# A decoder layer on one core: VectorE computes the softmax weights of 3 of 50 key tiles in three units, and all score groups have three banks

**Profile.** The page is one execution under the profiler, slowest core; times in us unless marked ns, Lnnn a source line. Parts: engine busy times, 40 slices in busy tenths (PEclk is TensorE's granted clock), DMA queues, the critical chain, the costliest instruction groups (busy, mean ns, idle before and its releaser), DMA issues.

```text
span 964.2 us, 15333 instructions
## 1 busy us (share of the span) xinstructions
PE 864.8 (90%) x6269; PEld 269.3 (28%) x6269; DVE 183.4 (19%) x498; ACT 853.4 (89%) x685; POOL 46.8 (5%) x104
## 2 busy tenths in 40 slices
PE   6977889998888888888889998999999999998897
PEld 3552222222111111111112232223222322223443
DVE  5765644321000000000002220101010001000432
ACT  5667987999999999999999998999999999998332
POOL 4000000000000000000000013000000000010300
PEclk9988999999999899999999998999999999999999
DMA  4252006511111111221111115232232221010120
GB/s 148 104 192 52 1 1 167 187 33 34 37 36 33 38 33 40 48 43 44 33 33 37 37 39 125 46 58 56 55 58 58 55 64 45 35 75 1 34 99 12
DMA packets 24808, 56.10 MB, mean 58 GB/s; under 512 B 6986, under 2 KB 12084, under 8 KB 24476
## 3 DMA queue, kind: packets, MB, share of 16 engines
q1 hardware_dynamic: 21276, 44.18, 18.3%
q0 software_dynamic: 3456, 10.88, 4.3%
HBM read 37.59 MB, written 9.59 MB: 49 GB/s over the span
## 4 chain that ended last, share of the span: by engine, by line
PE 40%; ACT 33%; issue 22%; DVE 3%; DMA 1%; another core or an unknown queue 0%; SPq 0%; ACTq 0%; DVEq 0%
ACT probs L828 33%; PE psum L1579 16%; PE psum L1543 9%; PE psum L1870 3%; PE psum L1878 3%; PE psum L1435 1%; PE psum L1475 1%; PE psum L1479 1%; PE psum L1695 1%; PE psum L1813 1%; DVE turned L1066 1%; PE psum L1575 1%; PE psum L1462 1%; PE psum L1681 0%; DMA ctx_region<-in_ctx 0%
## 5 line engine op out<-in xcount | busy, mean ns | idle before, releaser
L828 ACT ACTIVATE probs<-psum 128x1536 f32<-128x1536 f32 (+1 forms) x553 | 786.0, 1650 | 34.2 <-PE psum L1543 17.6
L1579 PE MATMUL psum<-probs,v_ctx 128*9 128x512 f32 x3200 | 422.6, 600 | 3.1 <-DVE turned L1066 2.3
L1543 PE MATMUL psum<-q_all,k_ring 32*128 32x512 f32 (+1 forms) x1792 | 280.2, 491 | 74.9 <-ACT probs L828 71.6
L1543 PEld LDWEIGHTS psum<-q_all,k_ring 32*128 32x128 f32 x1792 | 107.9, 184 | 471.0 <-ACT probs L828 429.0
L1066 DVE STREAM_TRANSPOSE turned<-psum 128x512 f32<-128x512 f32 x16 | 11.5, 717 | 347.2 <-PE psum L1575 332.2
L1579 PEld LDWEIGHTS psum<-probs,v_ctx 128*9 128x9 f32 x3200 | 47.6, 88 | 104.4 <-issue 97.6
L899 ACT ACTIVATE probs<-psum,b_sb 128x512 f32<-128x512 f32 x32 | 22.0, 687 | 37.1 <-PE psum L1870 34.0
L1579 PE MATMUL psum<-probs,v_self 128*9 128x512 f32 (+3 forms) x384 | 40.3, 518 | 1.8 <-DVE probs L1087 1.2
L705 POOL DMA_INDIRECT block_rows<-xn,slots x8 | 7.9, 986 | 561.4 <-DVE slots L1314 559.3
L1870 PE MATMUL psum<-xnT,w_region 128*128 128x512 f32 x64 | 34.3, 623 | 0.9 <-DVE xnT L1038 0.9
L1878 PE MATMUL psum<-probs,ctx_region 128*128 128x512 f32 x64 | 32.3, 592 | 0.0
(11 more groups left out here) (206 smaller groups left out, 393.8 us busy)
## 6 DMA issues: line engine op xcount, KB each, us to landing
k_ring<-kc_parts SPq DMA_DIRECT2D x256, 52.0 KB
k_ring<-kc_parts SPq DMA_DIRECT2D x256, 48.0 KB
kc_parts<-kparts_bc SPq DMA_DIRECT2D x8, 512.0 KB, 2.8
q_all<-w_region POOLq DMA_DIRECT2D x13, 256.0 KB, 4.7
q_all<-ctx_region POOLq DMA_DIRECT2D x13, 256.0 KB, 6.8
kc_parts<-probs SPq DMA_DIRECT2D x4, 512.0 KB, 3.0
w_region<-in_L_ffn_W SPq DMA_DIRECT2D x1, 2048.0 KB, 10.5
probs<-gate_rows SPq DMA_DIRECT2D x2, 1024.0 KB, 5.4
```

The source lines that it names most:

```text
L828: act.activation(probs[:, slot:slot + w, :], psum[:, at:at + w, :], ACT.Exp, scale=SC[ph]).then_inc(L[ph]["exp_done"], 1)
L1543: mm = pe.matmul(into[:, col:col + n_q], keys, q_all[rows, g, hf * HALF + q0:hf * HALF + q0 + n_q], start=True, stop=True)
L1579: mm = pe.matmul(into[:, q0:q0 + w], v_all[:, h, t, :], probs[:, place(ph, at)[1], col:col + w], start=first, stop=last)
```

**Timings so far.**

| what | value |
|---|---|
| time, median of 3 runs | 959.24 us (957.84 to 961.37) |
| the profiled execution: its own time, its span | 966.0 us, 964.2 us |
| TensorE (matmuls) busy | 864.8 us, 90% of the span |
| ScalarE busy | 853.4 us, 89% |
| VectorE busy | 183.4 us, 19% |
| score exponentials (line 828) | 553 instructions, 786.0 us |
| mean granted TensorE clock | 0.982 of full speed |

**Computes.**

```python
scale = D ** (-0.5)                                   # D = 8
q = (query @ Wq + bq).reshape(B, Nq, H, D).transpose(0, 2, 1, 3)
k = (key_value @ Wk + bk).reshape(B, Nkv, H, D).transpose(0, 2, 1, 3)
v = (key_value @ Wv + bv).reshape(B, Nkv, H, D).transpose(0, 2, 1, 3)
attn = jnp.einsum('bhqd,bhkd->bhqk', q, k) * scale    # 16 x 1024 x 6404 scores
attn = jnp.clip(attn, -CLAMP, CLAMP)
attn = jax.nn.softmax(attn, axis=-1)
x = jnp.einsum('bhqk,bhkd->bqhd', attn, v).reshape(B, Nq, Cq)
return x @ Wo + bo
```

**Patch.** In units two to four, key tiles 3, 15 and 40 leave the score groups. Their four lanes are scored one by one into the side bank, one lane in every fourth group, and VectorE computes the exponential in eight operations: it splits the score (now in units of ln 2, as the queries' weights are scaled beforehand) into an integer, whose power of two it builds in the exponent bits, and a rest, for which it evaluates a polynomial of degree five. The polynomial's leading factor is put into a scaled copy of the three tiles' values. TensorE sums the four lanes of such a tile eight groups after its last lane is scored. All groups of the cross-attention have three banks. VectorE's code for the second half's end moves into the branch of the fast path.

```diff
+VECTOR_TILES = (3, 15, 40)
+VECTOR_UNITS = (1, 2, 3)
...
             for t in range(KT):
+                if half * QUADS + g in VECTOR_UNITS and t in VECTOR_TILES:
+                    continue
...
-BESIDE = 198
-FIRST_BANKS = QUADS * KT * LANES
-BESIDE_AGAIN = 36 * 3
-CROSS_GROUPS, _ = score_groups(((BESIDE, (3, 3)), (FIRST_BANKS - BESIDE, (4, 3)), (BESIDE_AGAIN, (3, 3)),
-                                (len(PLANS[1][0]) - FIRST_BANKS - BESIDE_AGAIN, (3, 3))), NEXT_SLOT)
+CROSS_GROUPS, _ = score_groups(((len(PLANS[1][0]), (3, 3)),), NEXT_SLOT)
...
+VECTOR_LANES, VECTOR_SUMS = {}, {}
+for _unit in VECTOR_UNITS:
+    _half, _g = _unit // QUADS, _unit % QUADS
+    _before = unit_ends(1)[_unit - 1][3]
+    for _n, _t in enumerate(VECTOR_TILES):
+        for _r in range(LANES):
+            _at = -(-(_before - 2) // 4) * 4 + 4 * (LANES * _n + _r)
+            VECTOR_LANES[_at] = (_unit, _g, _half, _t, _r)
+        VECTOR_SUMS[_at + 8] = (_unit, _g, _half, _t)
...
+                def vector_lane(n, r):
+                    lane = n * LANES + r
+                    def step_of_lane(ins):
+                        steps[0] += 1
+                        ins.then_inc(s["vector_step"], 1)
+                        dve.wait_ge(s["vector_step"], steps[0])
+                    scores = bank(SIDE_BANK)
+                    dve.wait_ge(s["vector_ps"], lane + 1)
+                    step_of_lane(dve.tensor_scalar(vector_n, scores, ROUND, None, ALU.add))
+                    dve.scalar_tensor_tensor(vector_u, vector_n, ROUND, scores,
+                                             ALU.subtract, ALU.subtract).then_inc(s["vector_taken"], 1)
+                    dve.wait_ge(s["vector_taken"], lane + 1)
+                    step_of_lane(dve.tensor_scalar(vector_n.bitcast(I32), vector_n, 127.0 - ROUND, 2.0 ** 23, ALU.add, ALU.mult))
+                    if n >= 2:
+                        dve.wait_ge(s["vector_summed"], n - 1)
+                    weights = vector_p[n % 2][r]
+                    step_of_lane(dve.scalar_tensor_tensor(weights, vector_u, POWERS[4], vector_u, ALU.add, ALU.mult))
+                    for c in (3, 2, 1):
+                        step_of_lane(dve.scalar_tensor_tensor(weights, weights, POWERS[c], vector_u, ALU.add, ALU.mult))
+                    dve.scalar_tensor_tensor(weights, weights, POWERS[0], vector_n, ALU.add, ALU.mult)\
+                        .then_inc(s["vector_made"], 1)
+                    dve.wait_ge(s["vector_made"], lane + 1)
...
                 while n < len(ends):
+                    if ph == 1 and n in VECTOR_UNITS:
+                        for i in range(len(VECTOR_TILES)):
+                            for r in range(LANES):
+                                vector_lane(VECTOR_UNITS.index(n) * len(VECTOR_TILES) + i, r)
...
                     unit(n)
...
+            def vector_scores(at):
+                _, g, hf, t, r = VECTOR_LANES[at]
...
+                if lane:
+                    pe.wait_ge(s["vector_taken"], lane)
+                keys = slot * PIECE + (t - t0) * P
+                pe.matmul(bank(SIDE_BANK), k_ring[rows, keys:keys + P], q_all[rows, g, hf * HALF:(hf + 1) * HALF],
+                          start=True, stop=True).then_inc(s["vector_ps"], 1)
+            def vector_sums(at):
+                _, g, hf, t = VECTOR_SUMS[at]
+                n = sorted(VECTOR_SUMS).index(at)
+                pe.wait_ge(s["vector_made"], LANES * (n + 1))
+                for r in range(LANES):
+                    mm = pe.matmul(bank(OUT_BANK)[ROWS * r:ROWS * r + VC, :], vector_v[:, LANES * g + r, VECTOR_TILES.index(t), :],
+                                   vector_p[n % 2][r], start=False, stop=False)
+                mm.then_inc(s["vector_summed"], 1)
...
                     if group in beside:
                         beside[group]()
+                    if ph == 1 and group in VECTOR_SUMS:
+                        vector_sums(group)
+                    if ph == 1 and group in VECTOR_LANES:
+                        vector_scores(group)
```

More of the change, by code:

```diff
@@ L8 @@
+import math
 from contextlib import ExitStack
@@ L52 @@
 CROSS_SCALE = float(HD) ** -0.5
+LN2 = math.log(2.0)
+QUERY_SCALE = CROSS_SCALE / LN2
+ROUND = 1.5 * 2.0 ** 23
+LEAD = -0.0013276471992752258
+POWERS = (-753.2122192382812, 522.0867309570312, -180.93753051757812, 41.80864715576172, -7.287735462188721)
+VECTOR_TILES = (3, 15, 40)
+VECTOR_UNITS = (1, 2, 3)
 EPS = 1e-5
@@ L241 @@
     SUMMED_AT + n for n in (3, 12, 14, 16, 21, 27, 29))
-assert GROUPS[1][SUMMED_AT + 35][1] == 3
-B2_AT, COUNT_AT, TURN_AT, HIDDEN_AT = (SUMMED_AT + n for n in (33, 37, 57, 77))
+B2_AT, COUNT_AT, TURN_AT, HIDDEN_AT = (SUMMED_AT - SUMMED_AT % 4 + n for n in (36, 40, 60, 80))
 BLOCK_STEP, OUTPUT_STEP = 16, 8
+VECTOR_LANES, VECTOR_SUMS = {}, {}
[7 more added lines that the diff above has]
+        VECTOR_SUMS[_at + 8] = (_unit, _g, _half, _t)
+    assert _at + 8 < unit_ends(1)[_unit][3]
 assert all(HIDDEN_AT + n not in {batch_ready(1, m) for m in range(len(PLANS[1][1]))} for n in range(0, EARLY * BLOCK_STEP, OUTPUT_STEP))
@@ L270, in piece_scored @@
     return GROUP_OF[1][last] + 1
+for _at, (_, _g, _half, _t, _) in VECTOR_LANES.items():
+    assert _at + 2 < piece_scored(load_of(_half, _g, _t)) - 1
 def decoder_layer(nc, x, ctx, wqvk, wo_s, wq, bq, wk, bk, wv, bv, wo_x, bo, rw, rb, w1, b1, w2, b2, out):
@@ L344, in decoder_layer @@
             .rearrange("p (h q) -> p h q", h=NHALF)
+        blocks = kparts_bc[:, :, :, :].rearrange("p a i c -> p (a i c)").rearrange("p (j d) -> p j d", d=D)
+        v_space = v_self[:, :, :, :].rearrange("p h t v -> p (h t v)")
+        rest = v_space[:, 0:HALF]
+        w_space = w_quads[:, :, :, :, :, :].rearrange("p w g r j d -> p (w g r j d)")
+        vector_p = ([kparts_bc[:, n // 2, n % 2, :] for n in range(LANES)],
+                    [w_space[:, r * HALF:(r + 1) * HALF] for r in range(3)] + [v_space[:, 0:HALF]])
+        vector_n, vector_u = attnT[:, 0:HALF], attnT[:, HALF:2 * HALF]
+        vector_v = v_gen[:, :, :].rearrange("p t c -> p (t c)")[:, 0:H * len(VECTOR_TILES) * VC]\
+            .rearrange("p (h t c) -> p h t c", h=H, t=len(VECTOR_TILES))
         stats = sb("stats", [P, NBLK, 6])
@@ L359, in decoder_layer @@
         x_high, x_plain, x_low = kparts_bc[:, 0, 1, :], kparts_bc[:, 1, 0, :], kparts_bc[:, 1, 1, :]
-        blocks = kparts_bc[:, :, :, :].rearrange("p a i c -> p (a i c)").rearrange("p (j d) -> p j d", d=D)
-        v_space = v_self[:, :, :, :].rearrange("p h t v -> p (h t v)")
-        rest = v_space[:, 0:HALF]
         ones = sb("ones", [P, P])
@@ L436, in decoder_layer @@
             "sq_self norms_self sq_ctx norms_ctx sq_cross norms_cross cols_done colsT_ps bounded_made "
-            "block_ps block_done picked experts_made xs_cleared rows_moved weights0 weights1 weights2 weights3 "
+            "vector_ps vector_step vector_taken vector_made vector_summed block_ps block_done picked experts_made xs_cleared rows_moved weights0 weights1 weights2 weights3 "
             "pool_step kctx_stored0 kctx_stored1 kctx_stored2 ktail_made "
@@ L449, in decoder_layer @@
             "uniform stored heads " + ("", "nan_ps step")[ph]).split()} for ph in range(2)]
-        SC = [SELF_SCALE, CROSS_SCALE]
+        SC = [SELF_SCALE, LN2]
         N_CONSTS = 1 + 3 + 2 + 4 + BLOCKS + 1 + E
@@ L813, in _ @@
             act.wait_ge(s["wlate_loaded"], 16 * LATE)
-            quad_weights(2, wq_sb[:, :], Q_SIGNS, s["wcross_quads"])
+            quad_weights(2, wq_sb[:, :], [sign * QUERY_SCALE for sign in Q_SIGNS], s["wcross_quads"])
             def gap_exponentials(hf):
@@ L833, in exponentials @@
                             act.activation(ptail[:, hf * HALF:(hf + 1) * HALF], bank(SIDE_BANK), ACT.Exp,
-                                           scale=CROSS_SCALE).then_inc(s["tail_exp"], 1)
+                                           scale=LN2).then_inc(s["tail_exp"], 1)
                     if ph == 1 and g == GAP_AT:
@@ L1055, in signed_biases @@
                 dve.wait_ge(s["wlate_loaded"], 16 * LATE)
-                step(dve.tensor_scalar(bq_quads[:, :], bq_quads[:, :], q_sign[:, 0:1], None, ALU.mult), "dve_step")
+                step(dve.tensor_scalar(bq_quads[:, :], bq_quads[:, :], q_sign[:, 0:1], QUERY_SCALE, ALU.mult, ALU.mult), "dve_step")
             def normalise(ph, beside=None):
@@ L1094, in normalise @@
                             beside[group]()
+                steps, lanes_made = [0], [0]
+                def vector_lane(n, r):
[20 more added lines that the diff above has]
+                    dve.wait_ge(s["vector_made"], lane + 1)
+                if ph == 1:
+                    for i, t in enumerate(VECTOR_TILES):
+                        ins = dve.tensor_scalar(vector_v[:, :, i, :], v_ctx[:, :, t, :], LEAD, None, ALU.mult)
+                    step(ins)
                 while n < len(ends):
+                    if ph == 1 and n in VECTOR_UNITS:
```

(41 more changed lines are left out.)

**Forecast.** ScalarE was taken to bound the kernel where the change acts. From 959.2 us, 8.7 us less for the banks taken from ScalarE and 1.7 us more for VectorE's lateness gave 952.2 us, range 948 to 957.5 eight times in ten.

**Effect.** The kernel now needs 1.3% less time.

The changed kernel took 947.74 us (median of 4 runs, 945.66 to 950.52) against 960.31 us before in the same comparison; the ratio is 0.9871, 95% interval 0.9832 to 0.9910. It is faster by 12.6 us (8.6 to 16.1 by the interval). The forecast was 952.2 us with a range of 948.0 to 957.5, so the direction held and the time lies 0.3 us under the range.

The account below looks back on a forecast made before the run.

Parts of the forecast that it names:

- What bounds the stage: Between two closings of a unit, ScalarE bounds the kernel, busy 88.61 of 89.0 us; TensorE, busy 76.34, has room.
- The price of a group of three: In units two to four, 62.7 groups at 1.375 us take 86.2 us a unit, saving 2.9 us each, 8.7 in all.
- What a lane costs VectorE: A lane's eight operations on 128x512 take VectorE 5.5 to 5.8 us; lanes are scored 5.5 us apart.
- What VectorE's lateness costs: VectorE starts unit two some 6.5 us late and TensorE waits for finished weights; 1.7 us taken, between about 1 and 5.5.
- The strongest way to the other side: A lane of 6.3 us or more makes each unit wait 6 to 9 us for last weights: about 972 us; slower 0.07.

**Why the time fell by 12.6 us and not by 7.0.**

The words first. In units two to four, three of the eight units of cross-attention, the changed kernel gives VectorE three of 50 key tiles. A bank is 128 x 512 scores in PSUM, a group of three is one exponential of ScalarE over three banks, a lane is one bank of scores that VectorE turns into weights, and the end is what follows the last unit.

The main cause of the gain is the one that was forecast: ScalarE, which sets the pace in units two to four, exponentiates 36 banks fewer. The three units fell from 267.2 us (3 x 89.07, undisturbed) to 257.2 us. Of these 10.0 us the missing banks give 16.1 (the changed kernel took 271.0 us there with all tiles on ScalarE and 254.9 us with the three tiles left out), groups of three in place of four and three take back 3.8 (271.0 against 267.2), and VectorE's lanes take back 2.3 (257.2 against 254.9). Another 3.1 us came from the end, 73.8 in place of 76.9 us. Together these are 13.1 us, against 12.6 us in the medians (8.6 to 16.1 by the interval).

The two profiled executions are further apart, 964.2 against 942.5 us. The one of before held two disturbances, 4.4 us in units five to eight and 2.7 us in unit two, and it closed its first unit 1.5 us later (250.5 against 249.1 us), as far apart as two profiles of the changed kernel (249.1 and 251.5 us).

**What bounds the stage: right.** The prediction said that ScalarE bounds units two to four and that TensorE has room. After, ScalarE was busy 84.78 of 85.09 us in unit four and TensorE 79.91.

**The price of a group of three: the step that failed.** The prediction took 1.375 us from units five to eight of the kernel before (800 banks in threes, 366.8 us) and came to 258.6 us for 188 groups. With the three tiles left out these groups took 254.9 us, 1.356 us a group. The 366.8 us were not clean. In ten other profiles, of the changed kernel and of variants of both, the same stretch took 362.4 us. What made the difference stands in the trace of before, in the timeline of ScalarE and in the engines' stretches after it (busy us of TensorE's matmuls, its weight loads, VectorE, ScalarE and GpSimd, then the granted clock, the DMA engines' share and GB/s):

```profile
583.64 4.13 ACT L828 ACTIVATE probs<-psum 128x1536 f32<-128x1536 f32 x3 [2.13 <-remote]
```

```profile
582.00:584.00 2.00, 1.04 (x11) 0.11 (x8) 0.00 (x0) 0.36 (x1) 1.60 (x2) 1.00 0.21 72
...
586.00:588.00 2.00, 2.00 (x11) 0.29 (x3) 0.00 (x0) 1.77 (x2) 1.15 (x1) 0.50 0.08 16
588.00:590.00 2.00, 2.00 (x11) 0.13 (x8) 0.00 (x0) 1.45 (x1) 0.00 (x0) 0.50 0.88 256
```

ScalarE idled 2.13 us for something that the profile calls remote (another core or an unknown queue), TensorE ran dry, and was then granted 0.50 of its clock (1.2 GHz) for some 7 us, in which it could not feed ScalarE (1.45 us busy of 2). The prediction spread these 4.4 us over 267 groups and multiplied by 188, which is 3.1 us; by the clean 362.4 us the price is 1.359 us a group. The other 0.6 us are groups that cost a little less in units two to four (1.356 us). Together the price was 3.7 us of the miss. A sign of it was at hand: the profiled execution of before took 966.0 us where the median was 959.24.

**The moved code: not priced at all.** The prediction put nothing, and gave no reason, for VectorE's code for the end going into the branch of the fast path. With this move as the only change, the kernel before took 957.11 against 960.40 us (ratio 0.9962, 0.9943 to 0.9981); with the code put back alone, the changed kernel's end took 77.0 in place of 73.8 us. Behind the branch VectorE began 1.5 us later (2.83 us of waiting, where the projection ends the wait after 1.32), TensorE idled 1.47 us more and then ran its next matmuls at a granted clock of 0.69 (a mixture of 2.4 and 1.2 GHz) in that stretch. The wait of 2.83 us stood in the trace of before. The move was 3.1 us of the miss.

**What a lane costs VectorE: right.** Forecast 5.5 to 5.8 us, measured 5.54. It lay at the fast end, as the prediction supposed, because the operation with a single source in SBUF took 0.427 us, the seven others 0.69. The Trainium skill, page "VectorE: DVE Perf Modes", section "What auto-detection actually checks", gives a faster mode to an operation with a single source when source and destination are in SBUF and their outermost dimensions are even or equal. The trace agrees: 0.427 us with one source in SBUF, 0.691 us with one in PSUM.

**What VectorE's lateness costs: the size nearly right, the place wrong.** The prediction put 1.7 us on TensorE waiting for finished weights. The lanes cost 2.3 us, but no matmul of TensorE waited for finished weights (two weight loads did, 0.25 us each). It waited 7.5 us, in 14 places, to score a lane until VectorE had taken the lane before out of the side bank, the one bank that all lanes go through. That the size was near is luck. Once VectorE is late, four groups last one lane, 5.54 us, in place of 5.42 (4 x 1.356), until the lanes of the unit are through or VectorE has caught up. The three units took 1.8, 0.4 and 0.1 us longer than with the tiles left out. Three runs show it: with the first lane of each unit four groups later these waits were gone and the three units took 255.15 us; with one of a lane's eight operations taken out (4.81 us a lane) they took 255.41; with one done twice (6.26 us a lane) 280.98. Most of TensorE's waiting cost nothing: where it did not wait for VectorE it waited for ScalarE instead, 14.2 us with the later lanes against 8.1 us in the changed kernel. The bounds of this term held a slip as well: with a lane of 5.8 us the prediction's own figures give 4.6 us in unit two (6.5 + 12 x 5.8 us against 13 steps of 5.5 us), not 3.5.

**The strongest way to the other side: right in size, not in place.** The prediction said that a lane of 6.3 us would make the kernel slower than before, some 972 us, by waits for the last weights. With a lane of 6.26 us it took 968.83 us, but TensorE waited at the lanes' scores again, 24.3 us, and only 2.5 us for finished weights. So 0.7 us more in a lane, about an eighth of it, turn a gain of 12.6 us into a loss of 8.4 (968.83 against 960.40).

Put together: 3.7 us for the group's price and 3.1 for the moved code, less 0.6 for VectorE's waits, are 6.2 us. The gain was 5.6 us larger than forecast (12.6 against 7.0); the 0.6 us between are well inside the interval. The time itself missed the forecast by 4.5 us, as the kernel before took 960.31 us in this comparison and not the 959.24 from which the forecast counted.

Left open: whether the wait behind the branch is the fetch of its code (the instruction packets are there, their engine isn't named); what disturbed unit two of the profile before; and what the "remote" wait of ScalarE at 583 us was.

**What to carry to other kernels.**

Before a stretch gives a price, look at the granted clock and at the idle time of its bounding engine in that very stretch; one accident of 4.4 us, carried over by the group, was 3.1 us of this miss. A profiled execution well over the median is a reason to look. Price every part of a diff, also the one that only moves code: a branch just ahead of a serial end has a wait in the trace that can be read. Where a slower engine takes over some of a bounding engine's work through one buffer, what counts is its time for a piece against the spacing of the pieces, and it should start with nothing else on its hands: with a start four groups later the three units took 255.15 us in place of 257.24.

**What the runs showed of the hardware that was not expected.**

A late start of 1.5 us on VectorE became 3.1 us, since TensorE's idle time of 1.47 us was followed by a stretch at a granted clock of 0.69, partly at 1.2 GHz, with four matmuls in 3.48 us in place of 1.98. Stages that no such stretch touches repeat closely: in ten profiles of nine different programs units five to eight took 362.37 to 362.45 us.
